# Edge pass of a four-layer graph network: two additions moved from POOL to DVE, a scale moved to ACT, a second x3 buffer and another order of steps

### Which function is being tuned?

```python
x = _layernorm(x + L0(x, src, dst, edge_weight))   # three graph convolutions with batch norm and elu
x = _layernorm(x + L1(x, src, dst))                # x @ w_self.T + b + mean of neighbours of x @ w_neigh.T
x = _layernorm(x + L2(x, src, dst))                # four GCN layers with gelu, then a layer norm
x = _layernorm(x + L3(x, src, dst))                # two SAGE layers: relu(x @ ws1 + neigh @ wn1 + b1), then @ ws2, wn2, b2
```

### What does the change do?

It touches the edge pass alone. part0 writes into n_u0 and makes the addition of x there on DVE, so POOL's add0 goes (and outr is no longer used in this pass). sum3 adds x3 to the PSUM sums and then a4 on DVE, so POOL's add3 goes. n_x3b, its old target, becomes the second buffer of x3, taken by odd units. The scale of the first norm, a DVE multiply out of PSUM in sum1, becomes scale1, eight ACT activations. The plan gets other bodies and another order on all engines.

```diff
--- before.py
+++ after.py
@@ -200,11 +200,12 @@
         "copy0": (3, 17.93), "second": (8, 19.2), "root": (1, 19.33),
     },
     "edge_nodes": {
-        "relu1": (6, 1), "turn_n": (5, 2), "apply3": (5, 3), "hidden0": (6, 4), "apply4": (7, 5), "part0": (2, 6),
-        "turn3": (5, 7), "sum2": (4, 8), "second": (6, 9), "relu0": (6, 10), "copy_n": (5, 11), "sum1": (3, 12),
-        "add3": (6, 13), "turn0": (2, 14), "stats1": (2, 15), "load_a1": (3, 16), "sum3": (6, 17), "load_n1": (5, 18),
-        "load": (2, 19), "add0": (2, 20), "copy3": (5, 21), "hidden1": (5, 22), "load_a2": (3, 23), "copy0": (2, 24),
-        "load_a4": (5, 25), "root": (0, 27), "put": (7, 29), "scale": (0, 30), "product0": (2, 31),
+        "apply3": (5, 0.61), "relu0": (6, 0.96), "turn3": (3, 1.17), "turn0": (0, 1.43), "copy_n": (5, 2.28),
+        "sum2": (4, 2.46), "hidden1": (3, 4.59), "put": (8, 5.8), "hidden0": (3, 6.19), "stats1": (2, 6.85),
+        "scale1": (3, 7.02), "sum1": (3, 7.93), "load_n1": (3, 9.21), "apply4": (7, 10.78), "sum3": (6, 11.17),
+        "turn_n": (2, 11.36), "product0": (0, 11.87), "scale": (2, 11.89), "load": (0, 13.21), "load_a4": (5, 13.77),
+        "part0": (1, 14.66), "copy3": (5, 15.05), "load_a1": (1, 16.32), "second": (3, 17.1), "copy0": (2, 17.37),
+        "load_a2": (1, 18.16), "root": (2, 18.22), "relu1": (5, 19.55),
     },
 }
 
@@ -1387,6 +1388,10 @@
             def tiles(self, u):
                 return tiles_in(u) if self.edges else UT
 
+            def x3(self, u):
+
+                return n_x3b if self.edges and u.parity else n_x3
+
             def span(self, ap, u):
 
                 start = 0 if first(u.no) else (u.no - 1) * UE + FIRST_NODES
@@ -1428,7 +1433,7 @@
 
                 def load_a4(u):
                     nt = self.tiles(u)
-                    need(sp, Q("x3b_ready"), u.done - 1)
+                    need(sp, Q("u3_ready"), u.done - 1)
                     hold(sp, S)
                     sp.dma_start(uh[:, 0:nt, :], rows(tabs["a4"], u)).then_inc(Q("a4_in"), 16)
 
@@ -1450,25 +1455,11 @@
                 Q = self.Q
 
                 def add0(u):
-                    nt = self.tiles(u)
                     need(pool, Q("u0_turned"), u.done - 1)
                     need(pool, Q("n1_stats"), u.done - 1)
                     pool.wait_ge(Q("x_in"), u.done * 16)
-                    if self.edges:
-                        pool.wait_ge(Q("u0_part"), u.done)
-                        pool.tensor_tensor(n_u0[:, 0:nt, :], outr[0][:, 0:nt, :], n_xin[:, 0:nt, :], ALU.add
-                                           ).then_inc(Q("u0_ready"), 1)
-                    else:
-                        pool.tensor_tensor(n_u0[:, :, :], n_xin[:, :, :], over(c3_row), ALU.add
-                                           ).then_inc(Q("u0_ready"), 1)
-
-                def add3(u):
-                    nt = self.tiles(u)
-                    need(pool, Q("u3_ready"), u.done - 1)
-                    pool.wait_ge(Q("a4_in"), u.done * 16)
-                    pool.wait_ge(Q("x3_done"), u.done)
-                    pool.tensor_tensor(n_x3b[:, 0:nt, :], n_x3[:, 0:nt, :], uh[:, 0:nt, :], ALU.add
-                                       ).then_inc(Q("x3b_ready"), 1)
+                    pool.tensor_tensor(n_u0[:, :, :], n_xin[:, :, :], over(c3_row), ALU.add
+                                       ).then_inc(Q("u0_ready"), 1)
 
                 def put(u):
                     nt = self.tiles(u)
@@ -1490,14 +1481,16 @@
                             in_offset=bass.IndirectOffsetOnAxis(ap=column(dst_idx, u.no * DT + j), axis=0)
                         ).then_inc(Q("dst_in", u.parity), 16)
 
-                return {"dst_gather": dst_gather, "add3": add3, "add0": add0, "put": put}
+                if self.edges:
+                    return {"put": put}
+                return {"dst_gather": dst_gather, "add0": add0}
 
             def pe_steps(self, pe):
                 Q = self.Q
 
                 def turn0(u):
                     pe.wait_ge(Q("u0_ready"), u.done)
-                    need(pe, Q("u1_ready"), u.done - 1)
+                    need(pe, Q("u1_scaled" if self.edges else "u1_ready"), u.done - 1)
                     turn_over(pe, psA, n_u0, self.tiles(u)).then_inc(Q("u0_turned"), 1)
 
                 def product0(u):
@@ -1511,7 +1504,7 @@
                     else:
                         need(pe, Q("u3_ready"), u.done - 1)
                     pe.wait_ge(Q("x3_done"), u.done)
-                    turn_over(pe, psB0, n_x3, nt).then_inc(Q("x3_turned"), 1)
+                    turn_over(pe, psB0, self.x3(u), nt).then_inc(Q("x3_turned"), 1)
 
                 def turn_n(u):
 
@@ -1588,9 +1581,10 @@
                     self.apply(act, u, 3, "apply4", n_u3, n_out, "out_done", self.tiles(u))
 
                 def apply3(u):
-                    need(act, Q("x3_turned"), u.done - 1)
-                    need(act, Q("x3b_ready" if self.edges else "u3_ready"), u.done - 1)
-                    self.apply(act, u, 2, "apply3", n_u2, n_x3, "x3_done", self.tiles(u))
+                    free = u.done - (2 if self.edges else 1)
+                    need(act, Q("x3_turned"), free)
+                    need(act, Q("u3_ready"), free)
+                    self.apply(act, u, 2, "apply3", n_u2, self.x3(u), "x3_done", self.tiles(u))
 
                 def copy3(u):
                     nt = self.tiles(u)
@@ -1630,6 +1624,15 @@
                     need(act, Q("self_done"), u.done - 1)
                     act.activation(flat(n_xT, nt), psA[:, 0:nt * P], ACT.Copy).then_inc(Q("xT_ready"), 1)
 
+                def scale1(u):
+                    p = self.scaled(act, u, "scale1")
+                    act.wait_ge(Q("self_done"), u.done)
+                    need(act, Q("u2_ready"), u.done - 1)
+                    for j in range(self.tiles(u)):
+                        last = act.activation(n_u1[:, j, :], psA[:, j * P:(j + 1) * P], ACT.Copy,
+                                              scale=n_rs[p][:, j:j + 1])
+                    last.then_inc(Q("u1_scaled"), 1)
+
                 def root(v):
                     need(act, Q("scales"), v.done - 1)
                     for lane, step in enumerate(("stats1", "sum1", "sum2", "sum3")):
@@ -1640,7 +1643,7 @@
                 if not self.edges:
                     return {"apply3": apply3, "copy3": copy3, "apply4": apply4, "copy0": copy0, "root": root,
                             "relu0": lambda u: relu_half(u, 0), "relu1": lambda u: relu_half(u, 1)}
-                return {"apply3": apply3, "copy3": copy3, "copy_n": copy_n, "apply4": apply4, "copy0": copy0, "root": root,
+                return {"apply3": apply3, "scale1": scale1, "copy3": copy3, "copy_n": copy_n, "apply4": apply4, "copy0": copy0, "root": root,
                         "relu0": lambda u: relu(u, 0), "relu1": lambda u: relu(u, 1)}
 
             def dve_steps(self, dve):
@@ -1666,12 +1669,17 @@
                     nt = self.tiles(u)
                     need(dve, Q("out_done"), u.done - 1)
                     self.scaled(dve, u, "sum3")
+                    dve.wait_ge(Q("sage_done"), u.done)
                     if self.edges:
-                        dve.wait_ge(Q("x3b_ready"), u.done)
-                    dve.wait_ge(Q("sage_done"), u.done)
-                    dve.tensor_tensor(n_u3[:, 0:nt, :], tiles(self.psS, nt),
-                                      (n_x3b if self.edges else n_x3)[:, 0:nt, :], ALU.add
-                                      ).then_inc(Q("u3_ready"), 1)
+                        dve.tensor_tensor(n_u3[:, 0:nt, :], tiles(self.psS, nt), self.x3(u)[:, 0:nt, :], ALU.add
+                                          ).then_inc(Q("u3_part"), 1)
+                        dve.wait_ge(Q("u3_part"), u.done)
+                        dve.wait_ge(Q("a4_in"), u.done * 16)
+                        dve.tensor_tensor(n_u3[:, 0:nt, :], n_u3[:, 0:nt, :], uh[:, 0:nt, :], ALU.add
+                                          ).then_inc(Q("u3_ready"), 1)
+                    else:
+                        dve.tensor_tensor(n_u3[:, :, :], tiles(self.psS), n_x3[:, :, :], ALU.add
+                                          ).then_inc(Q("u3_ready"), 1)
                     dve.wait_ge(Q("u3_ready"), u.done)
                     self.stats(dve, u, 3, n_u3, nt)
 
@@ -1693,12 +1701,14 @@
                 def sum1(u):
                     nt = self.tiles(u)
                     rs = n_rs[self.scaled(dve, u, "sum1")]
-                    dve.wait_ge(Q("self_done"), u.done)
-                    need(dve, Q("u2_ready"), u.done - 1)
+                    if not self.edges:
+                        dve.wait_ge(Q("self_done"), u.done)
+                        need(dve, Q("u2_ready"), u.done - 1)
                     if self.edges:
                         dve.wait_ge(Q("a1_in"), u.done * 16)
-                    dve.tensor_tensor(n_u1[:, 0:nt, :], tiles(psA, nt), each(rs, 0, nt), ALU.mult
```

(14 more changed lines are left out.)

### What does the profiler show before the change?

How to read it: one execution, slowest core, us unless ns; L and a number is a source line. 1 busy time by engine, 2 the same in 40 slices (tenths; PEclk the granted TensorE clock), 3 DMA queues, 4 the chain that set the end, 5 groups by cost and what they waited for, 6 DMA issues and landing times. The chain is left out here.

```text
span 4950.7 us, 65888 instructions
## 1 busy us (share of the span) xinstructions
PE 3471.8 (70%) x18160; PEld 2559.8 (52%) x18160; DVE 3604.9 (73%) x6675; ACT 2516.1 (51%) x5632; POOL 3034.8 (61%) x2734
## 2 busy tenths in 40 slices
PE   0884543444436778888888887777889999758875
PEld 0331443333335556766665666655665666535654
DVE  7885454545559988997887879998985444559884
ACT  0000553545534457886776775456874444425554
POOL 0772757758756546665776767887765444116665
PEclk9997665656667789998888988888999999969997
DMA  3330333434434444553443443335653333135552
GB/s 123 103 103 21 102 95 109 127 98 128 127 122 162 159 152 154 179 169 114 137 137 118 132 135 99 111 110 172 218 187 117 109 107 105 58 120 176 176 174 80
DMA packets 238505, 634.34 MB, mean 128 GB/s; under 512 B 60749, under 2 KB 91306, under 8 KB 237409
## 3 DMA queue, kind: packets, MB, share of 16 engines
q1 hardware_dynamic: 152920, 477.53, 27.4%
q0 software_dynamic: 81536, 152.95, 11.3%
q10 hardware_dynamic: 3856, 1.64, 0.1%
HBM read 374.85 MB, written 258.59 MB: 128 GB/s over the span
## 5 line engine op out<-in xcount | busy, mean ns | idle before, releaser
L963 POOL DMA_INDIRECT raw<-tab_z,slot_idx x588 | 675.6, 1149 | 286.0 <-issue 173.3
L850 DVE BATCH_NORM_STATS2 n_st<-n_u 128x6 f32<-128x256 f32 x1960 | 693.2, 418 | 66.5 <-POOL n_u L1462 51.3
L963 POOL DMA_INDIRECT raw<-tab_g,slot_idx x588 | 577.3, 982 | 196.6 <-issue 180.4
L1462 POOL TENSOR_TENSOR n_u<-n_xin,c_row 128x1024 f32<-128x1024 f32 x98 | 232.4, 2371 | 501.6 <-PE wide L909 401.5
L915 PE MATMUL wide<-w_L_gnn_W,agg 128*128 128x128 f32 x2352 | 403.0, 342 | 160.7 <-DVE agg L1290 153.7
L915 PEld LDWEIGHTS wide<-w_L_gnn_W,agg 128*128 128x128 f32 x2352 | 388.6, 256 | 205.2 <-DVE agg L1290 153.9
L1556 PEld LDWEIGHTS wide<-ws,n_hT 128*128 128x128 f32 x3136 | 441.2, 229 | 81.2 <-issue 81.2
L1545 PE MATMUL wide<-n_x3T,ws 128*128 128x512 f32 x784 | 430.4, 681 | 63.2 <-ACT n_x3T L1603 43.7
L963 POOL DMA_INDIRECT raw<-tab_a,slot_idx x392 | 394.1, 1005 | 115.6 <-issue 113.3
L1290 DVE TENSOR_TENSOR_SCAN agg<-same,agg,wide 128x1024 f32<-128x1024 f32 (+1 forms) x192 | 440.7, 2295 | 30.4 <-PE wide L1101 17.7
L1556 PE MATMUL wide<-ws,n_hT 128*128 128x128 f32 x3136 | 459.9, 316 | 0.0
(11 more groups left out here) (256 smaller groups left out, 8466.2 us busy)
## 6 DMA issues: line engine op xcount, KB each, us to landing
xinh<-xs_x SPq DMA_DIRECT2D x120, 512.0 KB, 5.2
n_xin<-in_x_dram SPq DMA_DIRECT2D x98, 512.0 KB
out_dram<-n_out SPq DMA_DIRECT2D x98, 512.0 KB
tab_z<-outr SPq DMA_DIRECT2D x72, 512.0 KB
xs_x<-xnew SPq DMA_DIRECT2D x72, 512.0 KB, 4.7
tab_a<-outr SPq DMA_DIRECT2D x72, 512.0 KB, 2.8
tab_g<-outr SPq DMA_DIRECT2D x72, 512.0 KB, 3.0
xinh<-tab_a SPq DMA_DIRECT2D x48, 512.0 KB, 3.8
```

What stands on the lines that cost most here:

```text
L850: return dve.bn_stats(st[:, pair, :], src[:, j:j + 2, :].rearrange("p t f -> p f t"))
L963: pool.indirect_dma_start(out=raw[p][:, j, :], out_offset=None, in_=self.table, in_offset=bass.IndirectOffsetOnAxis(ap=column(self.idx, u. ...
L1462: pool.tensor_tensor(n_u0[:, :, :], n_xin[:, :, :], over(c3_row), ALU.add).then_inc(Q("u0_ready"), 1)
```

### What were the times without the change?

| | before |
|---|---|
| median of 3 runs | 4971.87 us (4961.94 to 4976.08) |
| profiled execution: its own time / its span | 4952.51 us / 4950.7 us |
| PE busy | 3471.8 us (70%) |
| DVE busy | 3604.9 us (73%) |
| ACT busy | 2516.1 us (51%) |
| POOL busy | 3034.8 us (61%) |
| granted TensorE clock, mean | 0.837 |

### Did it help?

The kernel now needs 0.63% less time.

The changed kernel takes 4935.9 us (median of 5 runs, 4925.32 to 4948.48), the kernel before 4970.81 us in the same comparison. The medians differ by 34.9 us. The ratio is 0.9937, 95% interval 0.9913 to 0.9960, which is about 31 us less: half of the 64 us forecast.

The account below looks back on a forecast made before the run. PE was taken to bound the edge pass: 16.7 us plus 1.0 for handoffs, 17.7 against 20.46 us a unit; 2.75 times 25 is 69 us, less 5 given back, so 4972 less 64 is 4908 us, between 4886 and 4942.

Parts of the forecast that it names:

- a unit of 17.7 us: Last (edge) pass: each unit falls from 20.46 to 17.7 us, 2.75 us less, times 25 is 69 us.
- PE keeps 16.7 and becomes the busiest: Edge pass unit: PE's work stays at 16.7 us, above DVE's 15.9 and ACT's 15.0.
- 1.0 us for handoffs between PE and ACT: Edge pass unit: second waits for relu1, hidden1, copy3 and, on ACT, apply4; 1.0 us added to PE's 16.7.
- the chain that holds its unit: Kernel before: a4 load, POOL's addition into x3b behind eight scatters, ACT's third norm into x3, DVE, next load; 20.46 us.
- DVE was forecast at 15.9 us a unit: DVE's 18.5 us, less 2.0 and 1.9 for POOL's slowing, less 1.2 for the scale, plus two additions of 1.23.
- ACT was bounded at 15.0: ACT's 11.8 us a unit plus at most 3.2 for the scale, taken from its norm of eight tiles.
- Filling and draining "cost about the same": Ends of the edge pass: pipeline one body deeper but of shorter bodies, so about equal cost; 5 us given back.
- POOL's additions slow DVE: Beside POOL's additions DVE's addition takes 3.25 us, 1.23 without; a small operation 2.08, estimated 0.2 alone.
- The scale on ACT: Edge pass: moving the scale to ACT takes 1.2 us a unit off DVE and adds at most 3.2 to ACT.

### Why half of the forecast came: the loads' order took the rest

**The main cause of the missing half.** The forecast was 4908 us, from a unit of 17.7 us (a unit is 1024 of the 25,000 edge rows). The changed kernel's steady unit takes 20.29 us (20.59 before), because one load, that of the table a4, closes a loop around it: it is issued last in a burst that starts only when the third norm's sum has freed the a2 buffer, lands 7.2 us later, and the fourth sum, the scales, the third norm and the next third norm's sum hang on it. DVE's work fell from 18.5 to 15.9 us a unit, but DVE now sits idle 3.5 us a unit for that load, so only 0.3 us reached the unit. With nothing but this load issued a body earlier, ahead of a2's, the unit takes 18.0 us and the kernel 4890.05 us instead of 4935.9. With it merely issued right behind a2's load instead of at the burst's end, the kernel takes 4880.82 us.

**The step that failed** is how the new unit was put together. The prediction let PE set it ("PE keeps 16.7 and becomes the busiest") and added 1.0 us for handoffs between PE and ACT: 17.7 us. A wait for a load was put at nothing. The kernel before has the a4 load in the chain that holds its unit, and the prediction named it there; but once POOL's addition behind it was gone, the sum had no term for it. The measured term is 3.5 us a unit. The forecast busy times held: DVE was forecast at 15.9 us a unit, and 0.777 to 0.787 of 20.3 us is 15.8 to 16.0. ACT was bounded at 15.0 and is at 13.6, since its eight scales take 2.18 us and not the 3.17 of a norm. With the a4 load issued a body earlier the unit of 18.0 us is close to the 17.7, but partly by chance: there PE's work is 16.0 us a unit and not 16.7, DVE's is 16.2, and what is left over is mostly DVE's waits for ACT's norms (1.2 us a unit). PE does not stand out as the busiest engine.

**Filling and draining "cost about the same": also wrong, in the other direction.** The prediction took the pipeline as one body (one round of the plan) deeper and gave back 5 us for it. From a unit's loads to its scatters it is eight bodies where it had been five, and the pass still got shorter at its ends. Of the 24 us by which it is shorter in the two traces, 16 to 19 came while the pipeline filled or drained, by where the line is drawn, and 5 to 8 from the steady units. What shortened the ends was not tested. So the half that did come is luck as far as the prediction goes: with the measured unit its own sum would give 25 x 0.30 less 5, or 2.5 us.

**POOL's additions slow DVE: right.** DVE's addition of 128x1024 fell from 3.25 to 1.23 us and its operation on 128x32 (4096 elements, where the prediction read 128) from 2.08 to 0.20 once POOL made no additions. That this is what they cost, and not only the wait for their results, was measured apart: two POOL additions a unit that no step waits for, put into the kernel with the earlier a4 load, cost 77 us (4966.71 against 4890.05 us); 2.9 of the 3.3 us by which the unit grew are longer DVE operations. The slowed DVE operations were those with two SBUF inputs; statistics with one input took 418 ns as ever. In the section on SBUF's two separate sides, the Trainium skill's "SBUF — State Buffer" says that DVE and GpSimd share a port pair under an exclusive lock, held for a whole instruction, and that a DVE operation with two SBUF inputs needs it against a GpSimd operation that reads SBUF. The traces agree: an addition beside POOL's took 3.05 us and ended 1.08 us after POOL did, close to its 1.23 us alone, and in the edge pass of the kernel before all 24 operations of 128x1024 with two SBUF inputs that began during a POOL addition ended 1.08 or 1.09 us after it.

**The scale on ACT: counted as 1.2 us a unit of DVE's work, worth nothing measurable.** With this scale, the multiply of the first norm, put back on DVE the changed kernel takes 4944.41 us against 4935.9, and the kernel with the earlier a4 load 4893.92 against 4890.05; the intervals overlap in both pairs. In the first it is hidden in DVE's wait for a4, in the second in DVE's waits for ACT.

**The new order of steps was needed, and the forecast gave it no term.** The same moved work in the old order takes 5048.16 us, 1.7% more than the kernel before: there the loads of z3 and n1 stand behind a4's, which waits for the fourth sum, and DVE waits 7.4 us a unit for z3. What each further detail of the new order brings, and the gain of x3's second buffer alone, was not tried.

### What carries over to other kernels?

When work moves off an engine, lay out the queue of loads again: for each load, when its buffer is free, what its queue waits for just ahead of it, and how long after its issue it lands in that burst. A load that stands in order behind another buffer's wait gets that buffer's cycle as its own. And take a wide elementwise operation on POOL as a cost to DVE as well, even when nobody waits for it, where DVE operations with two SBUF inputs can fall beside it.

### What did the runs show of the hardware?

- In the edge pass of the kernel before, POOL's addition of 128x1024 f32 took 2.3 to 2.4 us, and 2.6 to 3.4 when a DVE operation with two SBUF inputs was running as it began. DVE's own such operation takes 1.23 us and took up to 3.4 there and up to 4.1 beside two POOL additions that no step waited for; even one of 128x32 took 2.08. Statistics (one input) kept their 0.42 us beside POOL. Operations with one PSUM operand did too in the few that met POOL in this pass (1.22 us).
- A load of 512 KB issued last of a burst of five landed 6.8 to 8.8 us after its issue (median 7.4 of 15), issued second in the burst 4.2 to 5.9 (4.4), and issued a body earlier 3.4 to 4.4 (3.7).
- A unit's eight scatters of 128 rows mostly start 1.28 to 1.29 us apart, and while the pipeline drains the norm that refills the single n_out can start 2.2 to 2.3 us after the last of them started. That norm takes 3.2 us, and units followed each other 15.3 to 16.0 us apart there.
